# Cross-attention and a routed feed-forward block on eight cores: the first values' bank, the third query group and DVE's small operations change their places

## The chip, the cores and the metric

The program runs on 8 NeuronCores of one Trainium2 chip (two dies of four cores). Each core computes one of eight batch elements, and no core talks to another. The metric is the device time in microseconds (us) of the slowest core, as the median of several runs. A core has five engines that run their own instruction streams in order and meet at semaphores: TensorE (PE, matrix products into PSUM banks; PEld is its weight load), VectorE (DVE), ScalarE (ACT), GpSimd (POOL) and SyncE (SP, which only issues DMA transfers here).

## The reference, cut to what matters

Eight elements, each with 224 rows of x (512 wide) and 750 rows of context. All arithmetic is float32.

```python
x = x + xattn(layernorm(x), ctx, ctx, bias, mask)      # 16 heads of 32
x = x + ffn(layernorm(x))
# xattn
q, k, v = query @ w_q.T + b_q, key @ w_k.T + b_k, value @ w_v.T + b_v
scores = einsum('bthd,bshd->bhts', q * 32 ** -0.5, k) + attn_bias[None]
scores = where(key_padding_mask, NEG_INF, scores)
out = einsum('bhts,bshd->bthd', softmax(scores), v) @ out_proj_w.T + out_proj_b
# ffn: distance of each row to 32 prototypes, the two nearest are taken,
# weighted by a softmax of their distances, each with a rank-16 pair of matrices
dists = sqrt(max(|x|^2 + |p|^2 - 2 x p.T, 0)); w = softmax(-dists / t)
out = sum over the top 2 of  wt * (A[idx] @ (B[idx] @ x) + bias[idx])
```

## The kernel before

**Precision.** PE multiplies in a reduced float32 form. Each operand is therefore split into a high part (a rounding copy) and a low part (source minus high part), and a product of two tensors is three passes: high x high, high x low, low x high. ACT makes most high parts (`high_key`, `high_query`, `high_x`, `high_wv`, `high_wq`, `attended_high`), DVE the low parts that come from PSUM or belong to keys and x (`low_key`, `low_query`, `low_x`, `attended_low`), and POOL the low parts of the query, value, output and feed-forward weights (`low_wq`, `low_wv`, `split_out`, `split_fb`, `split_fa`).

**Units and quarters.** The 224 rows of x are two halves of 112 (index c), the 16 heads are four groups of 4 (index g). A *quarter* is one group and one half; the eight quarters run in the order of `QUARTERS`: (g, c) = (0,0), (0,1), (1,0), (1,1), (2,0), (3,0), (2,1), (3,1). A *unit* w is one head of a quarter, so there are 32 units, four to a quarter. For a quarter PE computes the scores of four heads in two column halves (`quarter_scores(q, 0)`, columns 0 to 375, and `quarter_scores(q, 1)`), into one PSUM bank for each head. For a unit DVE adds the bias and finds the maximum (`add(w, 0)` and `add(w, 1)`), ACT takes the exponential and its sum (`exp(w)`), PE transposes the 112 x 750 tile in six pieces (`turn`, line 1118), and DVE and ACT copy three pieces each out of PSUM (`copy`). When a quarter is copied, PE weighs the values with it (`weigh`, six tiles, 48 matmuls into `out_ps`).

**Segments.** A *segment* is what one `attended` call normalises: quarters 0 and 1, then 2 and 3, then 4, 5, 6 and 7 each alone. For it DVE inverts the sums of the exponentials (`invert`), widens them over 32 columns (`widen`, line 716), PE transposes them (`turn_sums`, in the unit listed in `SUM_UNITS`), ACT copies them (`sums_out`), and DVE multiplies (`attended`, line 726). ACT and DVE then make high and low part, and PE projects with the output weights (`project_out`, three matmuls, in the units of `O_UNITS`).

**The front.** Keys of groups 0 to 2 are accumulated tile by tile while context and weights land; the last of four tiles is done key by key (`last_keys`), with the transposition of the normalised x in between. Then come query groups 0 and 1, the mask (`spread_mask`), the first score half, some value steps, the second score half, and the loop over units. One *value step* is one matmul of 512 columns; 12 steps make one tile of 125 values, 72 make all. `VALUE_CUTS[w]` says how many steps are done before unit w's share; the shares fill PE between turns in units 0 to 10. The keys of group 3 come in units 12 to 17 (`LATE_KEYS`).

**Shared banks.** `out_ps` and `side_ps` hold query groups, value tiles, the prototype norms, late keys and the output projection one after another. `value_bank` and `query_bank` say which; a user waits until the one before it has been read out (`q_ready`, `v_ready`, `p2_ready`). Before the change, query groups 0 to 3 use out, side, out, out, and value tiles 0 to 5 use side, side, out, side, out, side.

**What sets the order.** The order of every engine is written out by hand: straight code for the front, then `for w in range(UNITS)` on PE, ACT and DVE with tables of unit numbers, then straight code for the tail. In the loop ACT does `exp(w + 1)` ahead of `copy(w)`. DVE does, in the slots of `SLOT_ADDS`, a first add, `copy(w)`, a second add and then small operations. In a unit that begins a quarter (w = 4q), the first add is the last of the old quarter, which releases the PE for the next quarter's first score half, and the second add reads that half. POOL's order is straight code; its last splits (`split_fb` after the last late key, then `split_fa` after a transfer) end with `fb_ready`, for which DVE's first `residual` (unit 29) waits. SP issues all loads in order; some wait for a stage that frees their memory.

## Time and profile before

| | |
|---|---|
| time, median of 3 runs | 148.87 us (147.88 to 149.86) |
| profiled execution | 149.21 us, its slowest core's span 147.4 us (core 1) |
| spans of the 8 cores in it | 143.0 to 147.4 us |
| busy on core 1 | PE 128.9, PEld 106.6, DVE 90.3, ACT 73.5, POOL 51.4 us |

Two rows of the page on core 1 show how the span is filled. They cut the span in 40 slices of 3.7 us; a digit is a share in tenths, and PEclk is the granted TensorE clock in tenths of full speed, so a 5 is 1.2 GHz and a 9 is 2.4 GHz.

```profile
PEld 7999877544577688878788678638646758687791
...
PEclk9999999955559999999999999985796899999999
```

A slice with a low PE digit is one in which PE waits. A PEclk of 5 means that everything PE does there takes twice as long. A busy PE at PEclk 5 is therefore not evidence of more work.

### The profile page before, as it was taken

Reading aid. Unit: us, or ns where it says so; the run is one execution under the profiler, and the core shown is the slowest. Engines: PE = TensorE matmul, PEld = TensorE weight load, DVE = VectorE, ACT = ScalarE, POOL = GpSimd, SP = SyncE. Lnnn points to the kernel's source line nnn. Section 1 sums busy time; section 2 is a strip of 40 time slices with the busy share of each in tenths; the row PEclk is TensorE's granted clock in tenths of the full one; section 3 lists DMA queues with packets and bytes.
Section 4 is the critical chain, followed back from the end, with each engine's and each line's share of the span. In section 5 each row is a group of like instructions: output and inputs, shape, how many; then the busy total and the mean of one; then the engine's idle time right before and its main releaser. Section 6 shows DMA issues by size and latency. Waiting matters only on the chain.

```text
span 147.4 us, 3162 instructions; the slowest of 8 cores (143.0 to 147.4 us)
## 1 busy us (share of the span) xinstructions
PE 128.9 (87%) x1179; PEld 106.6 (72%) x1179; DVE 90.3 (61%) x285; ACT 73.5 (50%) x166; POOL 51.4 (35%) x78
## 2 busy tenths in 40 slices
PE   7999987748698799999999799859957979999992
PEld 7999877544577688878788678638646758687791
DVE  0217799571714668756556686883587486577861
ACT  1532688620605585685383675654374295530220
POOL 6000484598000899000000004960897000347300
PEclk9999999955559999999999999985796899999999
DMA  4999999127800003500000000007000000000012
GB/s 117 194 276 307 232 221 279 37 40 202 214 13 2 0 0 98 191 0 0 0 4 0 4 2 4 0 4 281 7 0 0 0 4 0 7 0 0 2 34 90
DMA packets 7281, 10.57 MB, mean 72 GB/s; under 512 B 1185, under 2 KB 3970, under 8 KB 7266
## 3 DMA queue, kind: packets, MB, share of 16 engines
q1 hardware_dynamic: 6514, 9.03, 23.1%
q10 hardware_dynamic: 720, 1.34, 3.3%
q8 instruction: 9, 0.15, 0.4%
q0 software_dynamic: 32, 0.01, 0.2%
q14 instruction: 6, 0.05, 0.1%
HBM read 9.92 MB, written 0.46 MB: 70 GB/s over the span
## 4 chain that ended last, share of the span: by engine, by line
PE 66%; DVE 12%; DMA 8%; issue 6%; ACT 4%; POOL 1%; SPq 1%; DVEq 0%; ACTq 0%; POOLq 0%
PE prob_ps L1118 12%; PE side_ps L1056 10%; PE score_ps L1103 8%; PE out_ps L1135 8%; DMA x_in<-in_x 8%; DVE scores L663 4%; PE out_ps L1056 4%; PE side_ps L1029 3%; PE out_ps L963 3%; PE score_ps L1160 2%; PE score_ps L1212 2%; PE side_ps L1187 2%; PE out_ps L1187 2%; PE side_ps L1212 2%; PE score_ps L1036 1%
## 5 line engine op out<-in xcount | busy, mean ns | idle before, releaser
L467 ACT ACTIVATE scores<-scores,neg_max 112x750 f32<-112x750 f32 x32 | 29.3, 915 | 12.6 <-DVE neg_max L663 12.6
L1118 PEld LDWEIGHTS prob_ps<-ident,scores 112*125 112x125 f32 x192 | 26.9, 201 | 9.9 <-ACT scores L467 6.2
L1118 PE MATMUL prob_ps<-ident,scores 112*125 112x112 f32 x192 | 30.4, 293 | 3.8 <-ACT scores L467 1.9
L663 DVE CUSTOM_DVE_ANT_0 scores<-score_ps,bias_sb,half_max 112x374 f32<-112x374 f32 x32 | 18.6, 601 | 9.4 <-PE score_ps L1103 9.4
L663 DVE CUSTOM_DVE_ANT_0 scores<-score_ps,bias_sb 112x376 f32<-112x376 f32 x32 | 16.8, 543 | 4.8 <-PE score_ps L1103 4.8
L702 DVE COPY probs<-prob_ps 125x336 f32<-125x336 f32 x20 | 10.1, 505 | 9.1 <-PE prob_ps L1118 8.8
L329 POOL TENSOR_SCALAR w_first<-w_flat 128x512 fp32r<-128x512 f32 x4 | 2.6, 656 | 31.7 <-PE side_ps L1029 31.7
L479 ACT ACTIVATE probs<-prob_ps 125x336 f32<-125x336 f32 x20 | 8.9, 445 | 6.4 <-PE prob_ps L1118 6.1
L329 POOL TENSOR_SCALAR w_hi<-w_flat 128x512 fp32r<-128x512 f32 x8 | 4.9, 617 | 17.1 <-PE out_ps L963 12.0
L331 POOL TENSOR_TENSOR w_lo<-w_flat,w_hi 128x512 fp32r<-128x512 f32 x8 | 10.2, 1279 | 0.7
L1056 PE MATMUL side_ps<-w_hi,ctx_hi 128*125 128x512 f32 x16 | 7.5, 468 | 3.3 <-DVE q_lo L651 2.9
L1103 PE MATMUL score_ps<-kh_flat,q_hi 32*112 32x376 f32 (+1 forms) x64 | 7.9, 462 | 2.6 <-DVE neg_max L663 1.8
L1135 PE MATMUL out_ps<-probs,w_flat 125*32 125x112 f32 x240 | 9.2, 315 | 0.9 <-DVE attn L726 0.9
L980 PE MATMUL prob_ps<-ones 128*112 128x112 f32 x54 | 8.6, 323 | 1.1 <-DVE ones L626 1.1
L702 DVE COPY ctx_flat<-prob_ps 125x336 f32<-125x336 f32 x12 | 6.0, 503 | 4.9 <-PE prob_ps L1118 4.9
L980 PEld LDWEIGHTS prob_ps<-ones 128*112 128x112 f32 x54 | 8.3, 234 | 1.1 <-DVE ones L626 1.1
L857 DVE TENSOR_TENSOR ctx_lo<-ctx_flat,ctx_hi 128x750 fp32r<-128x750 f32 x4 | 3.7, 937 | 8.5 <-ACT ctx_hi L509 8.5
L1135 PEld LDWEIGHTS out_ps<-probs,w_flat 125*32 125x32 f32 x240 | 7.5, 134 | 1.9 <-DVE attn L726 1.0
L1036 PE MATMUL score_ps<-ctx_hi,w_first 128*128 128x376 f32 (+1 forms) x32 | 8.5, 336 | 0.0
L479 ACT ACTIVATE ctx_flat<-prob_ps 125x336 f32<-125x336 f32 x12 | 5.4, 446 | 5.6 <-PE prob_ps L1118 5.6
L1056 PE MATMUL side_ps<-w_hi,ctx_lo 128*125 128x512 f32 x16 | 7.6, 473 | 0.0
L1056 PE MATMUL side_ps<-w_lo,ctx_hi 128*125 128x512 f32 x16 | 7.6, 472 | 0.0
(221 smaller groups left out, 303.3 us busy)
## 6 DMA issues: line engine op xcount, KB each, us to landing
w_flat<-in_w_in_t SPq DMA_DIRECT2D x5, 256.0 KB, 12.4
w_flat<-in_w_in_t SPq DMA_DIRECT2D x2, 512.0 KB, 12.6
w_flat<-in_w_out_t SPq DMA_DIRECT2D x1, 1024.0 KB, 8.3
w_flat<-in_fb_t SPq DMA_DIRECT2D x1, 1024.0 KB, 5.1
w_flat<-in_fa_t SPq DMA_DIRECT2D x1, 1024.0 KB, 5.0
x_in<-in_x SPq DMA_DIRECT2D x2, 448.0 KB, 8.8
w_flat<-in_w_in_t SPq DMA_DIRECT2D x4, 192.0 KB, 9.6
ctx_flat<-in_ctx_t ACTq DMA_DIRECT2D x2, 375.0 KB, 9.5
```

Of the source, the lines that this page charges most:

```text
L329: eng.tensor_scalar(dst_hi, src, 1.0, 0.0, ALU.mult, ALU.add).then_inc(hi_done, 1)
L331: eng.tensor_tensor(dst_lo, src, dst_hi.bitcast(F32), ALU.subtract).then_inc(done, 1)
L467: nc.scalar.activation(scores[:, w % NSC, :], scores[:, w % NSC, :], ACT.Exp, bias=neg_max[:, w:w + 1], scale=-1.0, accum_out=sums[:, w:w ...
L479: nc.scalar.activation(probs_sb[q % NPB][:, h * ST + BT:(h + 1) * ST, :], prob_ps[1][0:SW, 0:BT * TW].rearrange("p (s t) -> p s t", s=BT), ...
L663: nc.vector.tensor_tensor_reduce(out=scores[:, w % NSC, cols], in0=score_bank[h][0:TW, 0:SH[f]], in1=bias_sb[:, QUARTERS[q][1], cols], sca ...
L702: nc.vector.tensor_copy(probs_sb[q % NPB][:, h * ST:h * ST + BT, :], prob_ps[0][0:SW, 0:BT * TW].rearrange("p (s t) -> p s t", s=BT))\
L980: nc.tensor.matmul(x_bank[1][0:TW, 0:TW], ones[:, :], ones[:, :], start=True, stop=True)
L1036: return nc.tensor.matmul(key_bank[j][:, 0:SH[f]], (w_hi, w_lo)[a][KEY][:, k, g * P:(g + 1) * P], (ctx_hi, ctx_lo)[c][:, k, SO[f]:SO[f] + ...
L1056: last = nc.tensor.matmul(value_bank[s][0:SW, :], (ctx_hi, ctx_lo)[a][:, k, s * SW:(s + 1) * SW], (w_hi, w_lo)[c][VALUE][:, k, :], start=( ...
L1103: last = nc.tensor.matmul(score_bank[h][0:TW, 0:SH[f]], (q_hi, q_lo)[a][rows, g, c * TW:(c + 1) * TW], (k_hi, k_lo)[b][rows, g, SO[f]:SO[f ...
L1118: last = nc.tensor.transpose(prob_ps[j][0:SW, s * TW:(s + 1) * TW], scores[:, w % NSC, (BT * j + s) * SW:(BT * j + s + 1) * SW], ident[0:T ...
L1135: last = nc.tensor.matmul(out_ps[h * D:(h + 1) * D, c * TW:(c + 1) * TW], v_sb[:, s, (g * HG + h) * D:(g * HG + h + 1) * D], probs_sb[q % ...
```

## The change

Eight kinds of edits, all of them of order or of place; no work is added or taken away.

- Banks: value tiles use out, out, side, out, side, out, and query groups out, side, side, side. The first value tile so waits for the reading of query 0 only. `values(0)` has a place of its own in unit 0, and twelve value steps instead of eight stand in the front; unit 0 has none.
- Query group 2 moves from unit 0 to the end of the front, group 3 from unit 1 to unit 0, on PE, ACT and DVE.
- POOL does the second half of the query weights (`low_wq(1)`) before the last key weights, ACT `high_wq(1)` before them as well, and ACT `high_wv(2)` before the queries' high parts.
- DVE does `scaled_bq` before x is there, `low_ctx(3)` ahead of `refine_root`, and two keys instead of three ahead of x; ACT and PE follow with two keys.
- DVE does `invert`, `widen` and `attended` between `copy(w)` and the second add. `attended` runs in units 14, 20, 23, 26, 30 (before 14, 18, 22, 26, 30), `attended_high` in 15, 21, 24, 26, 31 (before 15, 19, 23, 27, 31), `attended_low` in 16, 22, 25, 27, 31 (before 15, 19, 23, 27, 31).
- `O_UNITS`: the projection of segment 2 moves from unit 27 to 26.
- `WEIGH_UNITS` becomes a table of (quarter, first tile, last tile) for each unit.
- Waits that follow from the banks: the prototype norms wait for five value tiles, the first projection for the last keys.

```diff
--- before.py
+++ after.py
@@ -48,11 +48,14 @@
 LAST_SEG = len(SEGMENTS) - 1
 
 
-WEIGH_UNITS = [11, 13, 15, 17, 21, 25, 29]
-SEG_WEIGHED = [WEIGH_UNITS[q1 - 1] for q0, q1 in SEG_QUARTERS[:-1]]
+WEIGH_UNITS = {11: [(0, 0, 6)], 13: [(1, 0, 6)], 15: [(2, 0, 6)], 17: [(3, 0, 6)], 21: [(4, 0, 6)], 25: [(5, 0, 6)],
+               29: [(6, 0, 6)]}
+ATTEND_UNITS = {14: 0, 20: 1, 23: 2, 26: 3, 30: 4}
+ATTEND_HIGH_UNITS = {15: 0, 21: 1, 24: 2, 26: 3, 31: 4}
+ATTEND_LOW_UNITS = {16: 0, 22: 1, 25: 2, 27: 3, 31: 4}
 SUM_UNITS = [7, 9, 15, 17, 21, 25, 29]
 
-O_UNITS = {19: [(0, 0)], 23: [(1, 0)], 27: [(2, 0)], 28: [(3, 0)], 30: [(0, 1)], 31: [(1, 1)]}
+O_UNITS = {19: [(0, 0)], 23: [(1, 0)], 26: [(2, 0)], 28: [(3, 0)], 30: [(0, 1)], 31: [(1, 1)]}
 RESIDUAL_UNIT = 29
 NORMS_UNIT = 11
 
@@ -64,10 +67,10 @@
 WARM_NEXT = (4, 3, 0)
 K_TILES = 6
 KC = 3 * P
-QUERY_UNITS = {0: 2, 1: 3}
+QUERY_UNITS = {0: 3}
 LATE_KEYS = {12: (0, 4), 13: (4, 8), 14: (8, 12), 16: (12, 18), 17: (18, 24)}
 HIGH_KEY_UNITS = {14: 6, 17: 7}
-VALUE_CUTS = (8, 12, 16, 20, 28, 32, 40, 44, 52, 56, 64, 72)
+VALUE_CUTS = (12, 12, 20, 24, 32, 36, 44, 48, 56, 60, 68, 72)
 
 
 
@@ -200,8 +203,8 @@
         score_bank = [ps(f"score_ps{h}", [P, 512]) for h in range(HG)]
         acc = [side_ps, score_bank[3]]
         ring = [side_ps, out_ps]
-        query_bank = [out_ps, side_ps, out_ps, out_ps]
-        value_bank = [side_ps, side_ps, out_ps, side_ps, out_ps, side_ps]
+        query_bank = [out_ps, side_ps, side_ps, side_ps]
+        value_bank = [out_ps, out_ps, side_ps, out_ps, side_ps, out_ps]
         key_bank = ring + score_bank + [side_ps, side_ps]
         x_bank = prob_ps
         ROUTE_AT = E // 2
@@ -404,10 +407,10 @@
             low_wq(0)
             for k in range(KT):
                 low_wv(k)
+            low_wq(1)
             eng.wait_ge(wk_last_hi_ready, 1)
             eng.tensor_tensor(w_lo[KEY][:, :, KC:E], w_raw[KEY][:, :, KC:E], w_hi[KEY][:, :, KC:E].bitcast(F32),
                               ALU.subtract).then_inc(wk_last_ready, 1)
-            low_wq(1)
             eng.wait_ge(pt_loaded, 16)
             eng.tensor_tensor(pt_sq[:, :, :], pt[:, :, :], pt[:, :, :], ALU.mult).then_inc(pt_sq_ready, 1)
 
@@ -525,23 +528,23 @@
             eng.wait_ge(bias_col_loaded, 16)
             high_key(0)
             high_key(1)
-            high_key(2)
             for c in range(TC):
                 high_x(c)
             high_wv(0)
-            for j in range(3, K_TILES):
+            for j in range(2, K_TILES):
                 high_key(j)
             high_wv(1)
+            high_wv(2)
             eng.wait_ge(scaled_bq_ready, 1)
             high_query(0)
             high_query(1)
-            high_wv(2)
             high_wv(3)
+            high_wq(1)
             eng.wait_ge(wk_last_loaded, 16)
             nc.scalar.activation(w_hi[KEY][:, :, KC:E], w_raw[KEY][:, :, KC:E], ACT.Copy).then_inc(wk_last_hi_ready, 1)
-            high_wq(1)
             eng.wait_ge(wk_ready, KT)
             exp(0)
+            high_query(2)
             for w in range(UNITS):
                 if w + 1 < UNITS:
                     exp(w + 1)
@@ -552,11 +555,12 @@
                 copy(w)
                 if w in HIGH_KEY_UNITS:
                     high_key(HIGH_KEY_UNITS[w])
+                if w == 0:
+                    values(0)
                 if w in QUERY_UNITS:
                     high_query(QUERY_UNITS[w])
-                for seg, unit in enumerate(SEG_WEIGHED):
-                    if w == unit + 2:
-                        attended_high(seg)
+                if w in ATTEND_HIGH_UNITS:
+                    attended_high(ATTEND_HIGH_UNITS[w])
                 if w == NORMS_UNIT:
                     eng.wait_ge(p2_ps_ready, 1)
                     nc.scalar.activation(p2[:, :], side_ps[0:TW, 0:NP], ACT.Copy).then_inc(p2_ready, 1)
@@ -860,6 +864,8 @@
             for k in range(2):
                 low_ctx(k)
                 low_wk(k)
+            eng.wait_ge(bias_col_loaded, 16)
+            nc.vector.tensor_scalar(scaled_bq[:, :], bias_col[:, 0:NG], SCALE, None, ALU.mult).then_inc(scaled_bq_ready, 1)
             eng.wait_ge(x_loaded, 16)
             for c in range(TC):
                 variance(c, c, x_in[:, c, :])
@@ -867,16 +873,14 @@
             nc.vector.tensor_scalar(veps[:, :], mv[:, :, 1], EPS, None, ALU.add).then_inc(veps_ready, 1)
             low_ctx(2)
             low_wk(2)
+            low_ctx(3)
             refine_root()
-            low_ctx(3)
             low_wk(3)
-            eng.wait_ge(bias_col_loaded, 16)
-            nc.vector.tensor_scalar(scaled_bq[:, :], bias_col[:, 0:NG], SCALE, None, ALU.mult).then_inc(scaled_bq_ready, 1)
-            for j in range(3):
+            for j in range(2):
                 low_key(j)
             for c in range(TC):
                 low_x(c)
-            for j in range(3, K_TILES):
+            for j in range(2, K_TILES):
                 low_key(j)
             low_query(0)
             mask_bias(0)
@@ -887,6 +891,7 @@
             mask_bias(1)
             for h in range(HG - 1):
                 add(h, 1)
+            low_query(2)
             eng.wait_ge(temp_loaded, 16)
             nc.vector.tensor_scalar(t_neg[:, :], temp_col[:, :], -1.0, 0.1, ALU.mult, ALU.max).then_inc(temp_step, 1)
             eng.wait_ge(temp_step, 1)
@@ -901,21 +906,18 @@
                 if w == 3:
                     eng.wait_ge(bias_ready, 2 * TC)
                 copy(w)
+                if h == 0 and w:
+                    invert(q - 1)
+                    widen(q - 1)
+                if w in ATTEND_UNITS:
+                    attended(ATTEND_UNITS[w])
                 add_in_slot(w, *second)
                 if w in HIGH_KEY_UNITS:
                     low_key(HIGH_KEY_UNITS[w])
                 if w in QUERY_UNITS:
                     low_query(QUERY_UNITS[w])
-                if w % HG == 0 and w:
-                    invert(w // HG - 1)
-                for seg, unit in enumerate(SEG_WEIGHED):
-                    if w == unit + 1:
-                        attended(seg)
-                if w % HG == 0 and w:
-                    widen(w // HG - 1)
-                for seg, unit in enumerate(SEG_WEIGHED):
-                    if w == unit + 2:
-                        attended_low(seg)
+                if w in ATTEND_LOW_UNITS:
+                    attended_low(ATTEND_LOW_UNITS[w])
                 if w == RESIDUAL_UNIT:
                     residual(0)
                 if w == RESIDUAL_UNIT + 1:
@@ -1046,7 +1048,7 @@
                     if r == 0:
 
                         if s == 0:
-                            eng.wait_ge(q_ready, 2)
+                            eng.wait_ge(q_ready, 1)
                         elif s == 1:
                             eng.wait_ge(v_ready, 1)
                         elif s == 2:
@@ -1063,7 +1065,7 @@
                     eng.wait_ge(k_ready, 2)
                     eng.wait_ge(xt_ready, TC)
                 if g >= 2:
-                    eng.wait_ge(q_ready, 1 + 2 * (g - 2))
+                    eng.wait_ge(q_ready, g)
                 eng.wait_ge(wq_ready, g // 2 + 1)
                 three_passes(query_bank[g][:, 0:T],
                              lambda a, k: (w_hi, w_lo)[a][QUERY][:, k, g * P:(g + 1) * P],
@@ -1080,7 +1082,7 @@
 
             def prototype_norms():
 
-                eng.wait_ge(v_ready, ST)
+                eng.wait_ge(v_ready, ST - 1)
                 eng.wait_ge(pt_sq_ready, 3)
                 nc.tensor.matmul(side_ps[0:TW, 0:NP], ones[:, :], pt_sq[:, 0, :], start=True, stop=True)\
                     .then_inc(p2_ps_ready, 1)
@@ -1151,7 +1153,7 @@
                 if seg == 0:
                     eng.wait_ge(wf_ready, KT)
                     if c == 0:
-                        eng.wait_ge(p2_ready, 1)
+                        eng.wait_ge(k_ready, 2 * NG)
                     else:
                         eng.wait_ge(added, UNITS)
                 for a, d in PASSES:
@@ -1221,18 +1223,19 @@
             keep_warm(WARM_UP)
             for k in range(KT - 1):
                 first_keys(k)
-            last_keys(0, 3)
+            last_keys(0, 2)
             eng.wait_ge(ident_ready, 1)
             for c in range(TC):
                 eng.wait_ge(xn_ready, c + 1)
                 turn_rows(x_in, c, x_bank[c]).then_inc(xt_ps_ready, 1)
-            last_keys(3, K_TILES)
+            last_keys(2, K_TILES)
             query(0)
             query(1)
             spread_mask()
             quarter_scores(0, 0)
             value_steps(0, VALUE_CUTS[0])
             quarter_scores(0, 1)
+            query(2)
             for w in range(UNITS):
                 q, h = divmod(w, HG)
                 for j in range(2):
@@ -1247,9 +1250,9 @@
                     prototype_norms()
                 if w in LATE_KEYS:
                     late_key_steps(*LATE_KEYS[w])
-                if w in WEIGH_UNITS:
-                    for s in range(ST):
-                        weigh(WEIGH_UNITS.index(w), s)
+                for part, s0, s1 in WEIGH_UNITS.get(w, ()):
+                    for s in range(s0, s1):
+                        weigh(part, s)
                 for seg, c in O_UNITS.get(w, ()):
                     project_out(seg, c)
 
```

## Rows read from the trace of the kernel before

**Rows 1.** By stretch: us, PE, PEld, DVE, ACT, POOL busy, clock, DMA, GB/s.

```profile
28.40:31.30 2.90, 0.00 (x0) 0.00 (x0) 2.87 (x11) 1.94 (x3) 2.86 (x3) 0.77 0.00 0
31.30:43.50 12.20, 10.25 (x46) 7.47 (x47) 4.53 (x16) 2.37 (x5) 4.85 (x7) 0.50 0.58 142
...
50.50:80.70 30.20, 30.16 (x298) 24.88 (x296) 19.76 (x66) 19.26 (x43) 7.94 (x8) 1.00 0.10 36
80.70:92.20 11.50, 10.47 (x165) 8.91 (x163) 8.24 (x27) 7.23 (x17) 1.71 (x2) 1.00 0.01 4
92.20:103.50 11.30, 9.11 (x102) 7.12 (x101) 7.38 (x25) 5.82 (x14) 5.92 (x7) 0.77 0.27 93
103.50:115.60 12.10, 9.43 (x102) 7.25 (x102) 7.74 (x25) 5.72 (x14) 9.31 (x10) 0.80 0.01 2
115.60:123.30 7.70, 6.93 (x94) 5.35 (x93) 5.51 (x19) 5.72 (x14) 0.00 (x0) 1.00 0.01 2
```

**Rows 2.** Waits of PE: us in total, times, longest.

```profile
PE side_ps L1056 <- DVE q_lo L651: 2.9, 1, 2.9
PE prob_ps L1145 <- DVE rsum_wide L716: 2.2, 2, 1.5
...
PE out_ps L1135 <- DVE attn L726: 0.9, 1, 0.9
```

**Rows 3.** Front in order of time: start, us; bracket: idle before.

```profile
19.37 2.36 DVE L874 TENSOR_SCALAR scaled_bq<-bias_col 128x4 f32<-128x4 f32 x1
...
19.60 0.41 PE L1036 MATMUL side_ps<-ctx_hi,w_first 128*128 128x376 f32 x1 [0.60 <-DVE w_first L852]
...
28.44 2.50 POOL L401 TENSOR_TENSOR w_lo<-w_flat,w_hi 128x512 fp32r<-128x512 f32 x2 [1.77 <-ACT w_hi L518]
...
30.75 0.45 DVE L651 SCALAR_TENSOR_TENSOR q_lo<-side_ps,scaled_bq,q_hi 128x224 fp32r<-128x224 f32 x1
...
32.13 2.37 POOL L396 TENSOR_TENSOR w_lo<-w_flat,w_hi 128x1024 fp32r<-128x1024 f32 x1
```

**Rows 4.** The chain that ended last, merged: start, us, engine, line.

```profile
31.34 3.75 PE side_ps L1056 x8
35.09 1.22 PE score_ps L1103 x9
...
46.92 1.34 PE out_ps L963 x12
48.29 0.46 ACT q_hi L458
...
49.74 0.77 PE score_ps L1103 x8
...
51.64 0.64 PE prob_ps L1118 x6
...
57.26 0.94 PE out_ps L1056 x4
...
112.39 2.40 PE out_ps L1135 x48
...
121.43 1.29 PE out_ps L1135 x48
```

**Rows 5.** Line 716, the widening copy: shortest, median, longest ns.

```profile
L716 DVE COPY rsum_wide<-rsum x8: 226/227/1201, 56.3 to 126.1; 112x128 f32<-112x128 f32 x8
```

**Rows 6.** Page, costliest groups: the add's second half; busy, mean ns.

```profile
L663 DVE CUSTOM_DVE_ANT_0 scores<-score_ps,bias_sb,half_max 112x374 f32<-112x374 f32 x32 | 18.6, 601 | 9.4 <-PE score_ps L1103 9.4
```

**Rows 7.** Rear in order of time, POOL and DVE, 109 to 122.

```profile
110.09 1.26 POOL L331 TENSOR_TENSOR w_lo<-w_flat,w_hi 128x512 fp32r<-128x512 f32 x1
...
110.37 1.07 DVE L716 COPY rsum_wide<-rsum 112x128 f32<-112x128 f32 x1
...
112.02 1.26 POOL L431 TENSOR_TENSOR ctx_hi<-w_flat,ctx_hi 32x512 fp32r<-32x512 f32 x1
...
121.47 0.68 DVE L744 CUSTOM_DVE_ANT_0 w_flat<-side_ps,x_in 112x512 f32<-112x512 f32 x1
```

## The prediction

> **What bounds the kernel now.** I read the busy time by stretch first [rows 1]. The columns to see are the length, PE's busy time and, third from the end, the granted clock. From 28.4 to 31.3 PE does nothing at all; from then to 43.5 it runs at 0.50, the lower level (1.2 GHz). From 50.5 to 80.7 it is busy 30.16 of 30.20 us at full clock: there PE is the bound, and whatever arrives there earlier ends earlier. From 80.7 the stretches are groups of four units (a unit is one head and half), cut where DVE starts the copies of units 14, 18, 22, 26 and 30. They take 11.5, 11.3, 12.1 and 7.7 us. The last does the same kind of work as the two before it, at clock 1.00 instead of 0.77 and 0.80, with every engine below 7 us: the rear is held by waits between engines, and by the clock that falls after them. Next, PE's waits [rows 2]: 2.9 us in front for DVE's low part of query 1, which frees the values' bank, 2.2 us for the widened sums and 0.9 us for an `attn`. Then the front in order of time [rows 3], the chain [rows 4], and single operations [rows 5 to 7].
>
> **The front, part by part.** The terms are made on core 1, whose span is 147.4 us in an execution of 149.2.
>
> *Start of the last keys.* PE idles 0.60 us ahead of 19.60 for DVE's `low_wk(3)` [rows 3]. `low_ctx(3)`, now ahead of `refine_root`, leaves that path, and `scaled_bq`, 2.36 us in the same group, goes to where DVE waits for x. Gain 0.6: more, as the queries' start may lose its gap, is eaten by the copy `high_wv(2)`, which ACT now does before query 0's.
>
> *First values into query 0's bank.* The bank is free before the first scores are done, so the 2.9 us go: steps start at 27.8 instead of 31.34. A full-clock step costs 0.94 / 4 = 0.235, a half-clock one 3.75 / 8 = 0.47 [rows 4]. Twelve take 2.8, to 30.6. They need the four low value weights: step 9 at 29.9 needs the last, which POOL ended at 28.44 + 2.50 = 30.94. It had idled 1.77 before for ACT [rows 3], and ACT's copy comes earlier now, so 29.2 is possible; without that cover 1.0 us comes back. The second score half then takes 0.7, to 31.3; before, it ended at 35.09 + 1.22 = 36.3. That is 5.0 earlier with four steps more done.
>
> *Query 2 in the front.* It adds a wait: PE needs `low_wq(1)`, and the turns of unit 0 stand behind it. POOL did it last, at 32.13 + 2.37 = 34.5. It now skips ahead of a 1.27 us key split, so it ends at 33.3 at the latest and at 31.5 if the 1.77 us idle goes too. I take 31.8, nearer the idle-free end as ACT's copies are due then: 0.5 us idle for PE. Behind it ACT's query copy (0.46 [rows 4]) holds exp of unit 1. DVE's low part (0.45 [rows 3]) holds the three temperature steps (at most 0.23 each, as DVE's small copy [rows 5]) and the last add of quarter 0 (0.60 [rows 6]). PE's next scores wait for that add: 0.46 + 0.45 + 0.69 + 0.60 = 2.2 us, of which a turn covers 0.64 [rows 4]. So 1.6 us idle, because unit 0 now has no value steps. The key split moved behind lands 1.3 after 31.8, at 33.1; ACT needs it only at its first copy, behind query 2's copy (which can't end before 33.6) and an exp, so it costs nothing.
>
> *Up to the second half of quarter 1's scores*, PE does from 31.3: two queries at 1.34, scores 0.7, three turns at 0.64 and eight steps at 0.235, together 7.2, with 0.5 + 1.6 idle: 40.6 instead of 49.74. That is 9.1 earlier, and 20 steps are done instead of 16, another 0.94: 10.1 at best. For gaps between instructions that I cannot see I take off 0.7: 9.4. PE is the bound from there, so the lead stays. The lower end: clock at half from 31.3 (14.4 instead of 7.2), query 2 only at 33.3, 1.6 idle. That is 49.3, and 0.4 + 0.94 = 1.4 gained.
>
> *The clock.* The idle pieces (0.5 and 1.6) lie close together, as those did after which it fell. The nearest price is the stretch of 12.1 us at 0.80: 12.1 x 0.20 = 2.4 us lost [rows 1]. I charge one fall: 9.4 - 2.4 = 7.0.
>
> **The rear.** `attended(0)` moves ahead of unit 14's second add and of `low_key`, so the 0.9 us for it [rows 2] go. `invert` and `widen` of units 16, 20, 24 and 28, and `attended(1)` of 20, now fill DVE's wait for the next scores instead of following the add, and PE's transposed sums come a score pass earlier: the 2.2 us go too, inside the stretches below. What is late next is DVE's own eight adds and four copies, which is what the 7.7 us stretch shows. Both disturbed stretches at 7.7 would give 3.6 + 4.4 = 8.0; none would give 0. Two things are taken off. First, `widen` is 0.227 us in the middle and 1.20 at worst [rows 5]; where POOL's subtract started at 110.09, it took 1.07, to that operation's end [rows 7]. The widens of units 20 and 24 now stand before adds while POOL splits weights: 2 x (1.07 - 0.23) = 1.7. Second, one fall of the clock, 2.4: a weighing then takes 2.40 instead of 1.29 [rows 4]. So 8.0 - 1.7 - 2.4 = 3.9, and 4.8 with the 0.9.
>
> The row of 1.07 us agrees with a rule of the Trainium skill (SBUF — State Buffer, section Who interferes with whom): a DVE copy in a two-port mode and a GpSimd operation exclude each other for a whole instruction. By that rule a widen issued just after a subtract waits all of its 1.26 us; the term would be 2 x 1.26 = 2.5 instead of 1.7, and the time 0.8 later.
>
> *POOL's floor.* Its last split ends at 112.02 + 1.26 = 113.28, the residual that needs it starts at 121.47 [rows 7]. The chain starts from the late keys and moves with the front, so the rear can shrink by 8.2 us before it binds.
>
> *At nothing.* The weighing table now names six tiles at the units 11, 13, 15, 17, 21, 25, 29; the old loop did the same six there, so "weighed whole" changes no instruction. The late `attended_low` of units 16, 22, 25 and 27 replace equal ones; a projection in unit 26 instead of 27 falls where PE has room; `prototype_norms` and the first projection wait for things done units before. SP's weight and x loads wait for POOL's splits, which come earlier. Cover for all is the 50.5 to 80.7 stretch; the projections without it cost one pass, 0.9.
>
> **Sum.** 149.2 - 7.0 - 4.8 = 137.4 for the profiled execution. It stands 0.3 above the median of 148.87, so 137.1; I forecast 137.
>
> **Rivals.** *The rear gives nothing.* Freed waits are replaced by others (DVE behind POOL, turns behind the weighing) and the clock falls as often. For it: two stretches in a row had falls although PE was busy 9 of 12 us. Against: the 7.7 us stretch. 149.2 - 7.0 - 0.3 = 141.9. Chance 0.20.
>
> *The clock never falls.* Idle pieces stay short, in front and rear: 149.2 - 9.4 - 0.9 - 8.0 - 0.3 = 130.6. For it: the 2.9 us idle, the longest, is gone. Against: the clock is granted per core and the slowest of eight counts. Chance 0.14.
>
> *The front only moves its idle time.* PE waits for `low_wq(1)` at 33.3 instead of for query 1, the clock falls at once and returns no sooner, the rear keeps its waits: 149.2 - 1.4 - 0.3 = 147.5. Chance 0.10.
>
> *Slower.* The clock, fallen at unit 0 where no value steps are left to fill PE, does not return at 43.5 but stays low far into the PE-bound stretch. Each us at half costs 0.5; the front's 1.4 are used up after 2.8 us, at 46.3, and low until 56 costs 4.8 more: 149.2 - 0.3 + 4.8 = 153.7. It decides from about 52. Against: PE, once busy without a break, had the clock back by 43.5. Chance 0.04.
>
> **Chances and range.** The forecast keeps 0.52, with its own range of 133.5 to 140. A measurement of this kernel tells about 2% (3.0 us) from no change: faster is below 145.9, slower above 151.8. Faster takes the forecast, the rear rival and the unbroken clock: 0.86, less 0.01 for their edges, 0.85; within 2% is the moved idle time and that edge, 0.11; slower 0.04. The range 131 to 143.5 leaves out the last two rivals (0.14) and a part of the unbroken clock.
>
> **What would show it.** Right: value steps at once after the first scores, near 27.8, into `out_ps`; no wait of PE for DVE's `q_lo` in front; the second half of quarter 1's scores near 41 instead of 49.74; no wait of PE for `rsum_wide`; groups of four units from 18 to 26 near 8.5 us. Wrong: an idle piece of over 2 us ahead of query 2, `widen` over 1 us at every quarter, or a clock of 0.5 for over 4 us behind unit 0. The forecast fails most easily on the clock, whose price I took from a rear stretch.

## The result and the profile after

The changed kernel takes 133.31 us (median of 4 runs, 132.96 to 134.79) against 148.99 (4 runs, 147.88 to 149.86) for the kernel before beside it: a ratio of 0.897, 95% interval 0.886 to 0.909. That is inside the forecast range of 131.0 to 143.5, and 3.7 us below the 137 forecast: just below the forecast's own band (133.5 to 140), between it and the rival of the unbroken clock (130.6). Times below are medians of all executions and ratios are taken from undisturbed ones, as in some others one die shows a lower clock throughout.

The profiled execution took 133.39 us; its slowest core, core 0, spans 131.6. By stretch (length, busy time and instructions of PE, PEld, DVE, ACT and POOL, granted clock, DMA share, GB/s), the last four lines cut where DVE starts the copies of units 14, 18, 22, 26 and 30, as in [rows 1]:

```profile
28.30:31.30 3.00, 3.00 (x16) 2.14 (x12) 2.97 (x12) 1.47 (x2) 3.00 (x3) 1.00 0.00 0
31.30:37.20 5.90, 3.97 (x44) 3.15 (x43) 4.50 (x16) 3.19 (x7) 3.99 (x7) 1.00 0.75 229
37.20:40.70 3.50, 3.50 (x18) 3.50 (x18) 0.77 (x3) 0.71 (x2) 0.62 (x1) 0.52 0.47 108
...
43.40:73.08 29.68, 29.68 (x304) 24.55 (x304) 19.54 (x67) 19.04 (x44) 6.85 (x7) 1.00 0.11 36
73.08:83.91 10.83, 10.43 (x164) 8.89 (x163) 8.18 (x26) 7.12 (x17) 1.66 (x2) 1.00 0.01 4
83.91:91.33 7.42, 7.05 (x102) 5.45 (x102) 6.74 (x23) 5.74 (x14) 5.86 (x7) 1.00 0.00 0
91.33:99.31 7.98, 7.16 (x103) 5.49 (x102) 7.13 (x24) 5.91 (x15) 2.43 (x3) 1.00 0.39 134
99.31:107.38 8.07, 7.01 (x92) 5.43 (x92) 6.11 (x21) 5.83 (x14) 6.99 (x8) 1.00 0.01 2
```

In front, 12.20 us at clock 0.50 have become 3.50 at 0.52. The rear groups took 11.5, 11.3, 12.1 and 7.7 us before; now they take 10.83, 7.42, 7.98 and 8.07, none below clock 1.00 (nor on any of the other seven cores). Unit 14's copy starts at 73.08 instead of 80.70, 7.6 earlier. From it to the span's end it is 131.6 - 73.08 = 58.5 us instead of 147.4 - 80.7 = 66.7, 8.2 less. Together 15.8, the whole difference between the two profiled executions (149.21 and 133.39).

PE's waits on core 0 (us in total, times, longest), against [rows 2]:

```profile
PE side_ps L1038 <- DVE w_first L856: 1.9, 1, 1.9
PE score_ps L1105 <- DVE neg_max L667: 1.8, 2, 1.5
...
PE side_ps L965 <- POOL w_lo L399: 0.4, 1, 0.4
PE prob_ps L1147 <- DVE rsum_wide L720: 0.4, 1, 0.4
```

The 2.9 us for `q_lo` and the 0.9 for `attn` are gone, the 2.2 for the widened sums are down to 0.4 (0.4 to 1.1 over the eight cores). One wait has come, 1.5 us ahead of quarter 1's scores, which the prediction had (1.6). Another has grown: the one ahead of the last keys, 0.60 in [rows 3], is 1.9 here. The front in order of time, PE first (start, length; in brackets the idle time before and what ended it):

```profile
27.62 0.43 PE L1105 MATMUL score_ps<-kh_flat,q_hi 32*112 32x376 f32 x4
...
28.33 0.50 PE L1058 MATMUL out_ps<-w_hi,ctx_hi 128*125 128x512 f32 x1
...
31.30 0.44 PE L1105 MATMUL score_ps<-kh_flat,q_hi 32*112 32x374 f32 x4
...
32.53 0.34 PE L965 MATMUL side_ps<-xt_hi,w_hi 128*128 128x224 f32 x1 [0.44 <-POOL w_lo L399]
...
36.39 0.43 PE L1105 MATMUL score_ps<-kh_flat,q_hi 32*112 32x376 f32 x4 [1.49 <-DVE neg_max L667]
```

Then two lines of DVE and one of POOL that explain the new 1.9 us:

```profile
17.39 0.16 DVE L697 TENSOR_TENSOR nwt<-nwt,rstd 112x2 f32<-112x2 f32 x1
17.59 2.30 DVE L698 TENSOR_TENSOR shift<-nmean,nwt 112x2 f32<-112x2 f32 x1
...
17.52 2.36 POOL L399 TENSOR_TENSOR w_lo<-w_flat,w_hi 128x1024 fp32r<-128x1024 f32 x1 [1.36 <-ACT w_hi L517]
```

`shift` is as small as the line above it, which took 0.16 us. It started 0.07 after POOL's split and ended with it: 17.59 + 2.30 = 19.89 and 17.52 + 2.36 = 19.88. On the other seven cores it took 0.16, and their wait there is 0.2 us or less. The Trainium skill (SBUF — State Buffer, section Who interferes with whom) says that a DVE instruction with both inputs in SBUF contends with a GpSimd instruction that reads SBUF; the two rows agree.

### The profile page after: what moved, and what is told of

It is laid out like the page before. It is cut to its first block, busy times and chain, and to the rows that moved or that the text cites. A ratio compares the mean times of both kernels' runs of the same rounds, so it can differ in the third digit from the quotient of the medians.

```text
span 131.6 us, 3162 instructions; the slowest of 8 cores (128.9 to 131.6 us)
## 1 busy us (share of the span) xinstructions
PE 121.0 (92%) x1179; PEld 101.9 (77%) x1179; DVE 89.5 (68%) x285; ACT 72.7 (55%) x166; POOL 50.6 (38%) x78
## 4 chain that ended last, share of the span: by engine, by line
PE 61%; DVE 11%; DMA 8%; ACT 7%; POOL 5%; issue 4%; SPq 1%; DVEq 0%
PE prob_ps L1120 13%; DMA w_flat<-in_w_in_t 8%; PE score_ps L1105 8%; PE out_ps L1137 7%; PE out_ps L1058 7%; PE side_ps L1058 5%; PE side_ps L1031 4%; DVE scores L667 4%; PE side_ps L965 3%; POOL w_lo L404 3%; ACT kh_flat L455 3%; PE score_ps L1162 2%; PE side_ps L1189 2%; PE out_ps L1189 2%; PE score_ps L1214 2%
## 5 line engine op out<-in xcount | busy, mean ns | idle before, releaser
L1120 PEld LDWEIGHTS prob_ps<-ident,scores 112*125 112x125 f32 x192 | 25.6, 191 | 6.6 <-ACT scores L470 2.8
L1120 PE MATMUL prob_ps<-ident,scores 112*125 112x112 f32 x192 | 28.5, 281 | 1.8 <-DVE probs L706 0.8
L334 POOL TENSOR_TENSOR w_lo<-w_flat,w_hi 128x512 fp32r<-128x512 f32 x8 | 10.3, 1285 | 0.7
L332 POOL TENSOR_SCALAR w_hi<-w_flat 128x512 fp32r<-128x512 f32 x8 | 5.0, 628 | 11.3 <-DMA w_flat<-in_fa_t 6.8
L1105 PE MATMUL score_ps<-kh_flat,q_hi 32*112 32x376 f32 (+1 forms) x64 | 6.9, 419 | 1.9 <-DVE neg_max L667 1.8
L404 POOL TENSOR_TENSOR w_lo<-w_flat,w_hi 128x512 fp32r<-128x512 f32 x4 | 5.1, 1295 | 5.1 <-ACT w_hi L521 5.1
L1137 PE MATMUL out_ps<-probs,w_flat 125*32 125x112 f32 x240 | 7.0, 261 | 0.0
L1058 PE MATMUL out_ps<-w_hi,ctx_hi 128*125 128x512 f32 x16 | 6.7, 416 | 0.0
L1058 PE MATMUL out_ps<-w_hi,ctx_lo 128*125 128x512 f32 x16 | 6.6, 413 | 0.0
L1058 PE MATMUL out_ps<-w_lo,ctx_hi 128*125 128x512 f32 x16 | 6.3, 394 | 0.0
## 6 DMA issues: line engine op xcount, KB each, us to landing
w_flat<-in_w_in_t SPq DMA_DIRECT2D x5, 256.0 KB, 12.1
```

The costliest lines, as they stand in the source:

```text
L334: eng.tensor_tensor(dst_lo, src, dst_hi.bitcast(F32), ALU.subtract).then_inc(done, 1)
L404: eng.tensor_tensor(w_lo[VALUE][:, k, :], w_raw[VALUE][:, k, :], w_hi[VALUE][:, k, :].bitcast(F32), ALU.subtract).then_inc(wv_ready, 1)
L1058: last = nc.tensor.matmul(value_bank[s][0:SW, :], (ctx_hi, ctx_lo)[a][:, k, s * SW:(s + 1) * SW], (w_hi, w_lo)[c][VALUE][:, k, :], start=( ...
L1105: last = nc.tensor.matmul(score_bank[h][0:TW, 0:SH[f]], (q_hi, q_lo)[a][rows, g, c * TW:(c + 1) * TW], (k_hi, k_lo)[b][rows, g, SO[f]:SO[f ...
L1120: last = nc.tensor.transpose(prob_ps[j][0:SW, s * TW:(s + 1) * TW], scores[:, w % NSC, (BT * j + s) * SW:(BT * j + s + 1) * SW], ident[0:T ...
L1137: last = nc.tensor.matmul(out_ps[h * D:(h + 1) * D, c * TW:(c + 1) * TW], v_sb[:, s, (g * HG + h) * D:(g * HG + h + 1) * D], probs_sb[q % ...
```

## The experiments

**The two halves alone.** `front_only` keeps the change up to unit 1 and has the old rear: the old unit tables, the small operations behind the second add, the projection in unit 27. `rear_only` is the kernel before with the new rear.

```diff
 front_only (against the changed kernel)
-ATTEND_UNITS = {14: 0, 20: 1, 23: 2, 26: 3, 30: 4}
+ATTEND_UNITS = {14: 0, 18: 1, 22: 2, 26: 3, 30: 4}
...
                 add_in_slot(w, *second)
...
+                if h == 0 and w:
+                    invert(q - 1)
+                if w in ATTEND_UNITS:
+                    attended(ATTEND_UNITS[w])
+                if h == 0 and w:
+                    widen(q - 1)
```

> The changed kernel with the old order in the rear (invert, attended and widen behind the second add, attended in units 14, 18, 22, 26, 30, the projection in unit 27). Theory: the two halves of the change add up. Core 1 before started the copy of unit 14 at 80.7, the changed kernel at 73.1 on its slowest core, so this kernel keeps 7.6 us: 141.4 us, between 140 and 143, with the two disturbed groups of four units (18 to 22, 22 to 26) again at 11 to 12 us and the clock falling there. Rival: the rear became quick because it starts earlier or with the clock at full speed, not by its own order. Then 134 to 136 us, and the groups at 7.5 to 8 us.

> The kernel before with the new order in the rear alone. Theory: the rear's own order is worth 66.7 - 58.5 = 8.2 us from the copy of unit 14 to the end: 140.8 us, between 139.5 and 142.5, groups 18 to 22 and 22 to 26 at 7.4 to 8.1 us without a fall of the clock, and DVE's wait of 2.9 us in front unchanged. Rival (the rear follows the front): 147 to 149 us with groups of 11 to 12 us.

`front_only` took 140.34 us (ratio 0.944, 0.937 to 0.952), `rear_only` 141.31 (0.951, 0.943 to 0.959). Beside them the kernel before took 148.7, so the halves are worth 8.4 and 7.4 us; the whole change gained 15.7. They add up. By stretch (columns as above), `front_only` on core 0:

```profile
72.86:84.35 11.49, 10.46 (x164) 8.88 (x163) 8.19 (x26) 7.23 (x17) 1.66 (x2) 1.00 0.01 4
84.35:93.74 9.39, 7.12 (x102) 5.44 (x102) 7.38 (x24) 5.82 (x14) 6.00 (x7) 1.00 0.20 53
93.74:105.12 11.38, 9.60 (x102) 7.43 (x102) 7.32 (x25) 5.73 (x14) 8.73 (x10) 0.74 0.14 51
105.12:113.25 8.13, 7.36 (x93) 5.69 (x93) 5.48 (x19) 5.73 (x14) 0.60 (x1) 0.95 0.01 2
```

and `rear_only` on core 7:

```profile
80.88:91.70 10.82, 10.42 (x164) 8.88 (x164) 8.19 (x27) 7.11 (x17) 1.66 (x2) 1.00 0.01 4
91.70:99.09 7.39, 7.05 (x102) 5.44 (x101) 6.73 (x24) 5.74 (x14) 5.82 (x7) 1.00 0.00 0
99.09:107.73 8.64, 7.35 (x103) 5.50 (x101) 7.79 (x24) 6.34 (x16) 4.33 (x5) 1.00 0.34 124
```

With the old order the third group still takes 11.38 us at clock 0.74; the second took 9.39 without a fall here, less than the 11 expected, but 10.7 to 10.9 on six of the other cores. With the new order behind the old front the groups take 7.39 and 8.64 at 1.00. All cores together say it most plainly. From the copy of unit 14 to that of unit 31 their mean is 43.2 us before, 43.0 in `front_only`, 36.0 in `rear_only` and 36.0 after the change. So the early start changes next to nothing in the rear, whose gain comes from its own order of operations.

**What in the front.** `banks_only` is the kernel before with the exchange of banks (and the waits that follow) alone. `before_warm` and `before_warm14` leave the kernel before as it is and put matmuls of ones into PE's 2.9 us wait, 26 and 14 of them.

```diff
 banks_only (against the kernel before)
-        query_bank = [out_ps, side_ps, out_ps, out_ps]
-        value_bank = [side_ps, side_ps, out_ps, side_ps, out_ps, side_ps]
+        query_bank = [out_ps, side_ps, side_ps, side_ps]
+        value_bank = [out_ps, out_ps, side_ps, out_ps, side_ps, out_ps]
...
 before_warm14 (against the kernel before; 26 in before_warm)
             quarter_scores(0, 0)
+            eng.wait_ge(q_ready, 1)
+            for _ in range(14):
+                nc.tensor.matmul(out_ps[0:TW, 0:TW], ones[:, :], ones[:, :], start=True, stop=True)
             value_steps(0, VALUE_CUTS[0])
```

> The kernel before with the banks alone exchanged: value tiles in out, out, side, out, side, out, query groups in out, side, side, side, and the waits that follow. Query 2 stays in unit 0, query 3 in unit 1, eight value steps in front, the rear is the old one. Theory: the wait for query 1's low part and the fall of the clock behind it are most of the front's gain: 142.5 us, between 141.5 and 144, first value step within 0.3 us of the end of the first scores. Rival: the order of the queries carries the front, the bank's wait only moves to the weights' low parts: 146 to 148 us.

> The kernel before with 26 matmuls of the ones tile into query 0's free bank in the place where PE waits 2.9 us for query 1's low part. They compute nothing that is used. The wait stays, only the clock can gain. Theory: about half of the front's loss is the clock (12.2 us at 0.50 cost 6.1 us of PE, of which some is idle time anyway): the clock holds beyond 31.3, 144.5 us, between 143 and 146. Rival: it falls a little later, at the idle time ahead of the first turn, and only the wait itself counts: 147.5 to 149 us.

> The kernel before with 14 matmuls of ones (about 2.8 us) in PE's 2.9 us wait for the values' bank; nothing is moved. Theory (half of the front's gain is clock: without the wait's idle time the fall behind it does not come): 146.6 against 149.0, and quarter 1's second half of scores at 47.3. Rival (the fall only moves to the next idle time, at the queries of groups 2 and 3): 148.5 to 149.0, scores at 49.

`banks_only` took 145.17 us (0.975, 0.966 to 0.985), a miss: the exchange alone is worth 3.6 of the front's 8.4. Its first values follow the scores at once, as they should. But then comes a wait that the prediction did not list, PE behind ACT's exponentials in unit 0:

```profile
31.58 0.43 PE L1103 MATMUL score_ps<-kh_flat,q_hi 32*112 32x374 f32 x4 [0.36 <-DVE half_max L663]
34.48 1.44 PE L1118 MATMUL prob_ps<-ident,scores 112*125 112x112 f32 x6 [2.13 <-ACT scores L467]
```

In the kernel before it was there too, 1.9 us on core 2, inside the stretch at half clock. In `banks_only` the clock falls behind it (0.50 from 36 to 40 on core 1), so one fall has moved and not gone. The change puts query 2 into that place, where it feeds PE. That this makes most of the other 4.8 us is argued from this row and not shown: no run takes apart query 3's new place, the four value steps more and the small operations of POOL, ACT and DVE in front.

`before_warm` was filled too full: one such matmul costs about 0.2 us, so 26 take 5.37 on core 0 (from 27.62) and push the values back by 2.1. The clock did gain: its mean is 0.957 instead of 0.934, and on four of eight cores it never falls between 28 and 48. The delay took that back. The run took 148.22 (1.000, 0.996 to 1.005), against 144.5 expected. `before_warm14` fits the wait. By stretch on core 2:

```profile
28.00:32.00 4.00, 3.99 (x33) 3.65 (x33) 3.71 (x13) 1.99 (x4) 3.91 (x4) 1.00 0.00 0
32.00:36.00 4.00, 2.09 (x19) 1.29 (x18) 2.02 (x8) 1.34 (x3) 3.76 (x6) 1.00 0.52 175
36.00:40.00 4.00, 3.68 (x25) 2.87 (x25) 1.83 (x7) 1.02 (x3) 0.08 (x1) 0.71 0.83 255
40.00:44.00 4.00, 3.62 (x23) 3.25 (x23) 1.71 (x5) 2.18 (x5) 0.00 (x0) 0.86 0.02 4
```

The clock stays at 1.00 to 36 and falls for a shorter time behind the next idle stretch (PE is busy 2.09 of 4 us). Quarter 1's second scores start at 46.81 on core 2 instead of 49.30, close to the 47.3 expected. The time is 147.5 (0.991, 0.987 to 0.996), 1.3 less, between the two theories: 1.8 on the mean of the cores' spans (143.4 against 145.2). So keeping the clock up over this wait, with no instruction moved, is worth 1 to 2 us; the rest of the front's 8.4 does not come from it.

**The fall that is left.** `after_warm` fills the 1.5 us ahead of quarter 1's scores with 8 matmuls of ones. `add_first` takes them away: `low_query(2)` and the three temperature steps no longer stand ahead of quarter 0's last add.

```diff
 after_warm (against the changed kernel)
+                if w == 0:
+                    eng.wait_ge(q_ready, 3)
+                    for _ in range(8):
+                        nc.tensor.matmul(side_ps[0:TW, 0:TW], ones[:, :], ones[:, :], start=True, stop=True)
 add_first (against the changed kernel)
-            low_query(2)
-            eng.wait_ge(temp_loaded, 16)
...
                 copy(w)
+                if w == 0:
+                    low_query(2)
+                if w == 4:
+                    eng.wait_ge(temp_loaded, 16)
...
```

> The changed kernel with 8 matmuls of ones (about 0.2 us each, 1.6 us in all) put into PE's 1.5 us of idle time ahead of quarter 1's first scores; nothing is moved, the first scores of quarter 1 start at the same time as before them. Theory (the idle time brings the clock's fall of about 3.4 us, which costs 1.7): the fall goes and 131.6 comes out, against 133.3. Rival (the idle time alone is what the better order of DVE's steps takes away, the fall comes anyway or follows from something else): 133.3, or up to 0.3 more for what the matmuls push back.

> The changed kernel with DVE's low part of query 2 behind the first copy of unit 0, and its three temperature steps in unit 4, so that the last add of quarter 0 no longer stands behind them. Theory: PE's idle 1.5 us ahead of quarter 1's first scores goes, and with it the fall of the clock that follows it (3.4 us at half, 1.7 us lost): 130.4 us, between 129.8 and 131.3, clock 1.00 on nearly all cores. Rival: query 3 then waits for query 2's low part instead, the idle time only moves by one matmul group and the clock falls as before: 132.7 to 133.4 us.

`after_warm` took 132.97 us (0.895, 0.889 to 0.901). The fall goes, on all eight cores of its profile: the mean clock is 0.999 instead of 0.990. But the 8 matmuls took 1.82 us and pushed the next copy back by 0.5, and the mean span fell by only 0.7, from 130.4 to 129.8. By the copies, units 0 to 2 took 43.20 - 36.26 = 6.9 us on core 0 after the change, with the fall, 5.3 on core 7, without it, and 5.8 here. The fall costs 1.6 where it happens and the filling costs 0.5 everywhere. Six cores of eight gain 1.6 and all lose 0.5, which gives the 0.7. The theory's mechanism held, its 131.6 did not, and the times alone do not tell the two kernels apart.

`add_first` took 130.14 us (0.879, 0.867 to 0.891), as expected (130.4): some 3 us faster than the changed kernel (127.4 instead of 130.4 on the mean of the cores' spans). PE from 28 to 44 on core 4, then two stretches to the end of the rear:

```profile
28.00:44.00 16.00, 15.54 (x119) 12.75 (x118) 12.29 (x41) 9.76 (x22) 13.74 (x17) 1.00 0.37 109
44.00:69.00 25.00, 25.00 (x271) 20.69 (x271) 17.86 (x59) 15.99 (x39) 2.85 (x3) 1.00 0.13 43
69.00:106.00 37.00, 33.79 (x468) 27.05 (x468) 30.50 (x97) 25.32 (x61) 16.92 (x18) 1.00 0.10 31
```

The clock never falls here and PE idles 0.5 us in front. This is the fastest version run, together with `add_bias` below.

**What in the rear.** `widen_late` puts `invert` and `widen` back behind the second add, `attend_back` puts `attended` back, with its old units. `add_widen_late` repeats the first on `add_first`, which holds the clock better.

```diff
 widen_late (against the changed kernel), add_widen_late (against add_first)
                 copy(w)
-                if h == 0 and w:
-                    invert(q - 1)
-                    widen(q - 1)
                 if w in ATTEND_UNITS:
                     attended(ATTEND_UNITS[w])
                 add_in_slot(w, *second)
...
                     low_query(QUERY_UNITS[w])
+                if h == 0 and w:
+                    invert(q - 1)
+                    widen(q - 1)
```

> The changed kernel with invert and widen again behind the second add of a quarter's first unit; attended stays where the change put it. Theory: their place is what freed PE from the widened sums, and with it came the falls of the clock. The two groups of four units from 18 to 26 go from 7.4 and 8.0 back to 9 to 10 us, PE waits for rsum_wide again; 137 us, between 135.5 and 139. Rival: attended's units carry the rear, widen's place is free: 133 to 134 us.

> The changed kernel with attended again behind the second add, in units 14, 18, 22, 26, 30, its high and low parts and the projection of segment 2 in their old units; invert and widen stay ahead of the add. Theory: this costs the 0.9 us wait of the weighing in unit 15 and some 0.3 us of DVE's path in units 18 and 22: 134.8 us, between 134 and 136. Rival (attended carries the rear): 137 to 139 us and a clock that falls in the rear.

> The version with query 2's low part ahead (130.1 us), but the sums' inversion and widening put back behind the second score change of a quarter's first unit, as they stood before. Theory (PE waits 1.2 instead of 0.4 to 0.5 us for the widened sums in two quarters, as the trace of the first try with them put back shows): 131.4. Rival (the turn of the next unit covers it): 130.1. The prediction's own step charged the moved widening 1.7 us, by which putting it back would give 128.4.

`widen_late` took 134.86 to 139.89 us (137 expected), too wide a spread to tell. `attend_back` took 136.07 (0.912, 0.895 to 0.929; 134.8 expected). On its core 4, with the clock at 1.00, the copies of units 14 to 31 take 37.28 us instead of 36.24: PE's wait of 0.9 for `attn` is back. But on cores 1, 2, 3 and 7 the clock falls once in the rear (to 0.57 from 92 to 96 on core 1), and the mean of the eight cores is 38.5 instead of 36.0. So the place of `attended`, with the parts that move with it, is worth 1.0 on core 4 and about 2.5 on the mean.

`add_widen_late` took 137.36 us (0.918, 0.910 to 0.926) against 130.14 (0.879) without the edit. By the ratios that is about 6 us for fourteen small instructions, two in each of seven units, where 131.4 was expected. From unit 14's copy to unit 31's the cores take 37.4 to 43.4 us instead of 35.2 to 36.3. Core 4, DVE, POOL and PE:

```profile
95.56 1.26 DVE L720 COPY rsum_wide<-rsum 112x128 f32<-112x128 f32 x1
...
95.48 1.26 POOL L334 TENSOR_TENSOR w_lo<-w_flat,w_hi 128x512 fp32r<-128x512 f32 x1
...
85.57 0.29 PE L1149 MATMUL prob_ps<-ident,rsum_wide 112*128 112x112 f32 x1 [1.23 <-DVE rsum_wide L720]
...
96.97 0.42 PE L1149 MATMUL prob_ps<-ident,rsum_wide 112*128 112x112 f32 x1 [1.71 <-DVE rsum_wide L720]
```

and the stretches behind the two waits, from the waiting matmul to later copies:

```profile
85.57:89.47 3.90, 3.90 (x57) 3.46 (x58) 1.68 (x8) 1.87 (x5) 0.00 (x0) 0.58 0.58 223
96.97:101.36 4.39, 4.39 (x57) 3.87 (x58) 2.32 (x9) 1.50 (x4) 3.50 (x4) 0.50 0.00 0
101.36:105.36 4.00, 4.00 (x23) 3.01 (x23) 1.83 (x7) 1.74 (x4) 0.00 (x0) 0.50 0.00 0
```

The widening now follows POOL's subtract by 0.08 us and takes all of its 1.26. PE idles 1.23 and 1.71, and behind each the clock is down to 0.58 and 0.50; on core 1, whose two waits sum to 1.9, it stays at 1.00. The expectation priced the waits and left out the falls behind them. So both places rid the rear of its clock falls: with either put back, the clock falls in the rear on four cores of eight, and the widening's place is the dearer one.

**POOL's floor.** After the change DVE idles 1.57 us ahead of the first residual on core 0 (and on cores 3 and 5), where it follows POOL's last operation by 0.13 us:

```profile
105.36 1.27 POOL L434 TENSOR_TENSOR ctx_hi<-w_flat,ctx_hi 32x512 fp32r<-32x512 f32 x1
...
106.76 0.69 DVE L748 CUSTOM_DVE_ANT_0 w_flat<-side_ps,x_in 112x512 f32<-112x512 f32 x1 [1.57 <-issue]
```

That looks like the floor binding. `bias_early` moves POOL's last two operations ahead of its `fa` splits, so that the residual is free earlier; `add_bias` is the same on `add_first`.

```diff
 bias_early (against the changed kernel), add_bias (against add_first), POOL's order
-            split_fa()
             eng.wait_ge(fbias_loaded, 16 * NBLK)
             eng.tensor_scalar(fb_st, fbias[:, :], 1.0, 0.0, ALU.mult, ALU.add).then_inc(fb_ready, 1)
...
+            eng.wait_ge(fb_ready, 2)
+            split_fa()
```

> The changed kernel with POOL's two operations on the expert bias (fb_st) ahead of the last weight split instead of behind it, in POOL's wait for that split's transfer. In the changed kernel's trace DVE waits 1.57 us ahead of the first residual, which starts 0.13 us after POOL's last of these operations. Theory: POOL is the floor of the rear now; the wait goes and the time falls by 1.3 to 1.6 us: 131.9 us. Rival: the next wait takes its place (the centring waits for the last split, which then ends as late): 133 us, no change.

> The version with query 2's low part ahead of the temperature steps out of the way (130.1 us), and now POOL's two bias operations ahead of its last five weight splits, so that the residual no longer waits for POOL's last operation. Theory (the 1.57 us that DVE idles ahead of the residual is idle in any case, because the copy behind it waits for PE's next turn): 130.1, and the 1.57 us stands behind the residual, ahead of the copy. Rival (the prediction's floor: POOL's last split sets the end): 128.6, 1.5 less.

`bias_early` took 133.55 us (132.47 to 143.32), too wide a spread to tell. `add_bias` took 130.12 (0.877, 0.872 to 0.883), no change from 130.14. In `add_first` the residual waits for POOL on five of eight cores, in `add_bias` on none. Core 2 of `add_first`, where it waits, and then core 2 of `add_bias`:

```profile
102.10 0.69 DVE L748 CUSTOM_DVE_ANT_0 w_flat<-side_ps,x_in 112x512 f32<-112x512 f32 x1 [1.57 <-issue]
...
100.42 0.67 DVE L749 CUSTOM_DVE_ANT_0 w_flat<-side_ps,x_in 112x512 f32<-112x512 f32 x1
...
102.67 0.51 DVE L707 COPY probs<-prob_ps 125x336 f32<-125x336 f32 x1 [1.57 <-PE prob_ps L1123]
```

The residual goes 1.7 us earlier, and the same 1.57 us of idle time now stands behind it, where DVE waits for PE's turn. The next copy starts at 102.67; in `add_first`, behind the late residual, it started at 102.71. The floor was reached and cost nothing there. It has little to spare: on core 3 of `after_warm` POOL ended later, the residual waited 3.00 us, and the last group took 9.32 us instead of 7.4 to 8.1 on the other cores.

## Why the prediction was right or wrong, point by point

**Start of the last keys: failed.** It charged a gain of 0.6. The first scores start at 26.55 to 27.51 before, 26.95 on the mean, and at 25.85 to 27.77 after, 26.78 on the mean: 0.2. On core 0, the slowest, `shift` lost 2.1 us. That step took the stall of `scaled_bq` (2.36 us, [rows 3]) away and did not ask which other small operation of DVE could meet POOL's weight split. `shift`, or one of the three small steps on `nwt` just ahead of it, was caught on 6 of the 72 cores profiled with the new front, each time until POOL's split ended: one core in six of nine executions, and in five of them the slowest. `scaled_bq` had been caught on 13 of the 40 cores profiled with the old front. So the stall has become rarer and dearer: a caught core began its first scores 0.5 us later than the others on the mean then, and 3.3 now.

**First values, query 2, unit 0: right.** No wait for the bank; values at 28.33 instead of the 27.8 forecast, the 0.5 being the late start. Then 0.44 us idle for `low_wq(1)` (0.5 forecast) and 1.49 for the last add (1.6).

**The clock in front: right in kind, too dear.** One fall came, behind the idle time at unit 0, on six of eight cores. It lasted 3.5 us at 0.52, so 3.5 x 0.48 = 1.7 lost, not 2.4, the price from a rear stretch that [rows 1] shows as 12.1 us at 0.80. Without the fall, quarter 1's second scores were to start at 40.6, 12.8 after the first values. Cores 2 and 7, which had no fall, take 13.5, core 0 takes 15.1. So the fall cost 1.6, and 0.7 more went to gaps, which is what the prediction had taken off for them. On core 0 the scores start at 43.42, which is 40.6 + 0.5 for the late start + 0.7 + 1.6. (That core 7 has them at 40.34 is luck: its values began 0.9 before the forecast.) In total the front gave 7.6 instead of 7.0. The change also fed PE in unit 0, where it had waited 1.9 us for ACT's exponentials; no step of the prediction names that wait.

**The rear: this step failed.** The gross gain of the two disturbed groups was right: 7.42 + 7.98 = 15.4 is twice the 7.7 of [rows 1]. What was taken off it was wrong. The 2.4 for another fall: none came, since the waits for the widened sums, which brought the falls, are short now (`add_widen_late` shows them coming back with it, `attend_back` with `attended`). The 1.7 for blocked widening: its lengths in these groups on core 0 are 0.53 and 0.23 us instead of twice 1.07. On core 7 one took 1.19 and PE waited 1.0 us in two waits, without a fall; so the blocking exists, but in the new place there is time for most of it. The prediction's own rule would have made `add_widen_late` faster than `add_first`, 128.4; it was about 6 us slower. For the rest, `attended` gave 0.7 (11.50 to 10.83) instead of 0.9, the last group lost 0.4 (7.70 to 8.07), and what follows 0.1 (24.1 to 24.2). In the last group the blocking did count: the widening took 0.85 there, and in `add_bias` the group takes 8.0 to 8.1 us on the four cores with 0.85 and 7.4 on the four with 0.23. 0.7 + 8.0 - 0.4 - 0.1 = 8.2 instead of 4.8.

**POOL's floor: right that it costs nothing, its distance too large.** The rear shrank by 8.2 us, as much as the prediction, from [rows 7], gave it before the residual meets POOL, but that is chance. From unit 14's copy the residual moved forward by only 7.1 (40.77 to 33.68), and POOL's end moved back by 1.0 (32.58 to 33.55): they met 1.1 earlier than forecast.

**At nothing: right for the weighing.** Its order and times are unchanged: 48 matmuls in 1.29 us, as the fast one in [rows 4]. The moved `attended_low` and projection were not taken apart: `attend_back` moves them together with `attended`.

**The sum.** 149.2 - 7.6 - 8.2 = 133.4 against 149.2 - 7.0 - 4.8 = 137.4. Of the 4.0 missed, 3.4 lie in the rear. The time fell into the range because its low end reaches towards the rival of the unbroken clock, not because the rear's sum held. That rival was true of the rear alone; the change needed one more edit, `add_first`, to make it true of the front.

What stays open: how much idle time brings a fall. The 1.49 us at unit 0 brought one on six cores and none on two; in `add_widen_late` PE's first wait for the widened sums, 1.20 to 1.24 us on all eight cores, brought one on four of them.

## What to carry to other kernels

Price a wait of PE together with the fall of its clock behind it: a stretch at half clock that follows an idle piece belongs to that piece's cause. It goes with it (`after_warm`), or moves to the next idle piece if there is one (`banks_only`). When small operations are moved on an engine, ask what stands behind each in the queue (here a quarter's last add: `low_query(2)` and the temperature steps ahead of it cost some 3 us with the fall that followed), and which operation on POOL will run at that time. An idle gap ahead of an operation is not its price: move it away and see whether the gap only changes places.

## What the hardware showed beside this

An operation of 112 x 2 values took 2.30 us instead of 0.16: POOL had started a weight split 0.07 us earlier, and both ended together. And `attended_low`, 0.56 us in `add_bias`, took 1.18 in `add_first` on core 4 beside POOL's subtract, with 0.61 us of idle time for PE behind it; moving POOL's two operations ahead took that away in the rear of core 4, though no difference in the kernel's time could be measured.
